# Four of a block's seven pair-product tiles made during the block before, and the tile sum in two halves

### Which function is being tuned?

```python
e = jnp.stack([tbl_0[ids[:, 0]], ..., tbl_38[ids[:, 38]]], axis=1)      # 512 x 39 x 16
x0 = xk = e
for W in (f0, f1, f2):                       # (39*39, 128), (128*39, 128), (128*39, 128)
    z = jnp.einsum('bfd,bgd->bfgd', x0, xk).reshape(b, -1, d)
    xk = jnp.einsum('bpd,pm->bmd', z, W)
    outs.append(xk)
z = jnp.sum(jnp.concatenate(outs, axis=1), axis=-1)                     # 512 x 384
h = jnp.concatenate([z, dense_ctx], axis=1)
h = jnp.maximum(h @ W_top1 + b_top1, 0.0)
h = jnp.maximum(h @ W_top2 + b_top2, 0.0)
y = h @ W_top3
```

### What does the change do?

Of the seven pair products of a block, 0 to 3 instead of 0 and 1 are made in the block before, in its tiles 1 to 3 on GpSimd, and the high half of product 2 goes to ScalarE in tile 3 of that block. Each of the three pieces of `pairs` has a semaphore of its own, and `x0t` is loaded right behind the first piece instead of ahead of the third. The layer-0 steps and the transposes on TensorE stand about one step earlier, with three steps in tile 0 instead of two. GpSimd makes the ten row numbers in one instruction instead of ten, and the gathers stand between its products, without the waits on VectorE's products. Block 1's layer 0 goes unsplit, and block 3's rows are gathered in the first block into the early buffer. VectorE's tile sum becomes two sums over 64 of the 128 columns each, the second one after the next tile's first product.

```diff
-L0_AT = {(0, 7): 0, (0, 9): 1, (1, 1): 2, (1, 3): 3, (1, 5): 4, (1, 7): 6, (1, 9): 5}
-L0_AT_FIRST = {(1, 6): 0, (1, 8): 1, (2, 1): 2, (2, 4): 3, (2, 7): 4, (2, 9): 6, (3, 0): 5}
+L0_AT = {(0, 5): 0, (0, 7): 1, (0, 9): 2, (1, 1): 3, (1, 3): 4, (1, 5): 6, (1, 8): 5}
+L0_AT_FIRST = {(1, 6): 0, (1, 8): 1, (2, 0): 2, (2, 2): 3, (2, 4): 4, (2, 6): 6, (2, 8): 5}
+TURN_AT, TURN_AT_FIRST = (0, 8), (1, 5)
 WARMING = 3
 SPLIT = [2, 3, 4, 5]
 L0_END = 5
 NS = len(SPLIT)
-ZH_AT = {(0, 1): 2, (0, 3): 3, (0, 5): 4, (1, 2): 5}
-ZH_AT_FIRST = {(1, 4): 2, (1, 5): 3, (2, 1): 4, (2, 3): 5}
-assert all(sorted(at.values()) == SPLIT for at in (ZH_AT, ZH_AT_FIRST))
-SUM_AT, SUM_AT_FIRST = (2, 0), (3, 0)
-HIGH_AT = {(2, 2): 0, (2, 4): 1, (3, 0): 2}
+ZH_AT = {(0, 2): 3, (0, 4): 4, (1, 1): 5}
+ZH_EARLY_AT = {(3, 4): 2}
+assert sorted([*ZH_AT.values(), *ZH_EARLY_AT.values()]) == SPLIT
+SUM_AT, SUM_AT_FIRST = (2, 2), (3, 0)
+HIGH_AT = {(2, 4): 0, (3, 0): 1, (3, 2): 2}
 HIGH_AT_FIRST = {(3, 2): 0, (3, 3): 1, (3, 5): 2}
-LOW_AT = {(2, 2): 0, (2, 3): 1, (3, 0): 2}
+LOW_AT = {(2, 3): 0, (3, 0): 1, (3, 1): 2}
 LOW_AT_FIRST = {(3, 1): 0, (3, 2): 1, (3, 3): 2}
-SCALARS_AT = {(2, 3): 0, (2, 5): 1, (3, 2): 2}
+SCALARS_AT = {(2, 2): 0, (2, 3): 1, (3, 1): 2}
 PIECES = [(0, 2), (2, 4), (4, L0T)]
...
-SCR_DMAS, FIRST_DMAS, LOAD_DMAS = 3, 1 + SPT, 1 + SPT * len(PIECES)
+SCR_DMAS = 3
+PIECE_DMAS = [1 + SPT, SPT, SPT]
...
+def in_halves(b):
+    return not isinstance(b, int) or b >= 2
...
             def load_rows(b):
                 sp.wait_ge(scr_written, 16 * SCR_DMAS * (b + 1))
-                for first, end in PIECES:
+                for i, (first, end) in enumerate(PIECES):
                     sp.wait_ge(l0_steps, L0T * (b - 1) + end)
-                    if end == L0T:
-                        sp.wait_ge(tr_done, b)
-                        src = bass.AP(scr_rows.tensor, 0, [[0, SPT], [COLS, F], [1, COLS]])
-                        sp.dma_start(x0t[0:ROWS, :], src).then_inc(loaded, 16)
                     for k in range(SPT):
                         n = min(end, len(range(k, SHIFTS, SPT))) - first
                         src = bass.AP(scr_rows.tensor, (k + SPT * first) * COLS, [[COLS, F], [SPT * COLS, n], [1, COLS]])
-                        sp.dma_start(pairs[F * k:F * k + F, first:first + n, :], src).then_inc(loaded, 16)
+                        sp.dma_start(pairs[F * k:F * k + F, first:first + n, :], src).then_inc(loaded[i], 16)
+                    if i == 0:
+                        if b == 1:
+                            sp.wait_ge(z0_first, L0T)
+                        else:
+                            sp.wait_ge(z0_ready, L0T * (b - 1))
+                        sp.wait_ge(tr_done, b)
+                        src = bass.AP(scr_rows.tensor, 0, [[0, SPT], [COLS, F], [1, COLS]])
+                        sp.dma_start(x0t[0:ROWS, :], src).then_inc(loaded[0], 16)
...
-            def row_numbers(b, at, c):
-                if c == 0:
-                    pool.wait_ge(scr_written, 16 * SCR_DMAS * b)
-                else:
-                    pool.wait_ge(idx_ready, 3 + CH * (b - 3) + c)
-                    pool.wait_ge(acc_steps, (b - 3) * ND + GATHERS_FROM + c)
-                pool.tensor_tensor(idx[:, c:c + 1], ids_sb[:, at(c)], base_sb[:, c:c + 1], ALU.add).then_inc(idx_ready, 1)
+            def row_numbers(b, at):
+                pool.wait_ge(scr_written, 16 * SCR_DMAS * b)
+                pool.tensor_tensor(idx[:, :], ids_sb[:, at], base_sb, ALU.add).then_inc(idx_ready, 1)
...
             def z0(b, k):
-                if k == 0:
-                    pool.wait_ge(loaded, 16 * (FIRST_DMAS + LOAD_DMAS * b))
+                for i, (first, end) in enumerate(PIECES):
+                    if k == first:
+                        pool.wait_ge(loaded[i], 16 * PIECE_DMAS[i] * b)
...
             def block_of(b, ahead, ahead2, gather_ahead, at=None):
                 if ahead:
-                    z0(b + 1, 2)
-                    z0(b + 1, 3)
                     z0(b + 1, 4)
-                    pair_low_part(b + 1, 2)
                     z0(b + 1, 5)
                     pair_low_part(b + 1, 3)
+                if gather_ahead:
+                    row_numbers(b + 3, at)
+                if ahead:
+                    z0(b + 1, 6)
+                if gather_ahead:
+                    pool.wait_ge(idx_ready, b + 4)
                 spread(b, 0)
+                if gather_ahead:
+                    gather(0)
                 if ahead:
                     pair_low_part(b + 1, 4)
-                    z0(b + 1, 6)
-                spread(b, 1)
-                if gather_ahead:
-                    row_numbers(b + 3, at, 0)
+                if gather_ahead:
+                    gather(1)
                 if ahead:
                     pair_low_part(b + 1, 5)
-                for c in range(CH):
-                    if c == 2:
-                        spread(b, 2)
-                    if c == 6:
-                        spread(b, 3)
-                    if c == 8 and ahead2:
-                        z0(b + 2, 0)
-                    if c == 9 and gather_ahead:
-                        pool.wait_ge(idx_ready, 3 + CH * (b + 1))
-                    if c == 9 and ahead2:
-                        z0(b + 2, 1)
-                    if gather_ahead:
-                        if c < CH - 1:
-                            row_numbers(b + 3, at, c + 1)
-                        gather(c)
+                if gather_ahead:
+                    gather(2)
+                spread(b, 1)
+                if gather_ahead:
+                    gather(3)
+                if ahead2:
+                    z0(b + 2, 0)
+                if gather_ahead:
+                    gather(4)
+                spread(b, 2)
+                if ahead2:
+                    z0(b + 2, 1)
+                if gather_ahead:
+                    gather(5)
+                if ahead2:
+                    z0(b + 2, 2)
+                if gather_ahead:
+                    gather(6)
+                if ahead2:
+                    z0(b + 2, 3)
+                if gather_ahead:
+                    gather(7)
+                spread(b, 3)
+                if gather_ahead:
+                    gather(8)
+                if ahead2:
+                    pair_low_part(b + 2, 2)
+                if gather_ahead:
+                    gather(9)
...
-            def finish_tile(b, t):
+            def sum_half(t, first, end):
+                terms = parts[:, t % 2, :, :].rearrange("p k (j m i) -> p m (k j) i", m=M, i=2)
+                return dve.tensor_reduce(cur1[:, t % 2, first:end], terms[:, first:end, :, :], AX.XY, ALU.add)
+            def finish_first_half(b, t):
                 T = b * TILES + t
                 dve.wait_ge(act_prods, b * NA + A_OFF[t + 1])
                 dve.wait_ge(acc_steps, b * ND + D_OFF[t + 1])
                 if t >= 2 or not starts(b):
                     dve.wait_ge(g2_done, T - 1)
-                dve.tensor_reduce(cur1[:, t % 2, :],
-                                  parts[:, t % 2, :, :].rearrange("p k (j m i) -> p m (k j) i", m=M, i=2),
-                                  AX.XY, ALU.add).then_inc(c1_ready, 1)
+                sum_half(t, 0, M // 2)
+            def finish_second_half(t):
+                sum_half(t, M // 2, M).then_inc(c1_ready, 1)
...
                         if (t, n) == (0, 0):
                             low_part(b, TILES - 1)
+                        if n == 0 and (t or not starts(b)):
+                            finish_second_half((t - 1) % TILES)
                         if ahead:
                             if (t, n) == (SUM_AT_FIRST if starts(b) else SUM_AT):
                                 sum_cur0(b + 1, at)
                             low_at = LOW_AT_FIRST if starts(b) else LOW_AT
                             if (t, n) in low_at:
                                 low_part(b + 1, low_at[t, n])
-                    finish_tile(b, t)
+                    finish_first_half(b, t)
...
-                        zh_at = ZH_AT_FIRST if starts(b) else ZH_AT
-                        if ahead and (t, n) in zh_at:
-                            pair_high_part(b + 1, zh_at[t, n])
+                        if ahead and not starts(b) and (t, n) in ZH_AT:
+                            pair_high_part(b + 1, ZH_AT[t, n])
+                        if ahead2 and (t, n) in ZH_EARLY_AT:
+                            pair_high_part(b + 2, ZH_EARLY_AT[t, n])
                         if t == 0 and n == 0:
                             high_part(b, 3)
-                        if t == 0 and n == 2:
+                        if t == 0 and n == 1:
                             scalars(b, 3)
...
-                if k in SPLIT and not starts(b):
+                if k in SPLIT and in_halves(b):
                     i = SPLIT.index(k)
-                    pe.wait_ge(z0h_ready, (b - 1) * NS + i + 1)
-                    pe.wait_ge(z0l_ready, (b - 1) * NS + i + 1)
```

(144 more changed lines are left out.)

### What did one profiled run look like?

One profiled execution on the slowest core, in us unless ns is written; L12 is line 12 of the kernel. 1 busy time (PEld: TensorE's weight loads), 2 busy tenths in 40 slices (PEclk: granted clock), 3 DMA queues, 4 the chain that ended last, 5 costly groups with the idle time before them and its releaser, 6 DMA issues. The chain is left out here.

```text
span 720.5 us, 11962 instructions
## 1 busy us (share of the span) xinstructions
PE 647.5 (90%) x2571; PEld 473.9 (66%) x2571; DVE 537.1 (75%) x1152; ACT 524.1 (73%) x1846; POOL 451.6 (63%) x537
## 2 busy tenths in 40 slices
PE   0789899999999898989899999979898999989988
PEld 0257677676767676767677676757676777765663
DVE  1556769697878787887969697867879696988880
ACT  2157678787888787777788787857777787887762
POOL 6857976868595868686776859485867635101330
PEclk9989999999999999999999999999999999999999
DMA  7551321222222130413022222203130230301000
GB/s 200 119 115 55 60 64 44 61 52 61 52 40 74 36 78 10 97 15 88 18 63 49 60 52 60 53 10 101 11 89 18 64 91 0 106 1 40 30 1 0
DMA packets 58221, 40.29 MB, mean 56 GB/s; under 512 B 36625, under 2 KB 41055, under 8 KB 58202
## 3 DMA queue, kind: packets, MB, share of 16 engines
q1 hardware_dynamic: 52376, 38.73, 21.7%
q0 software_dynamic: 5120, 1.29, 2.1%
q10 hardware_dynamic: 706, 0.06, 0.1%
HBM read 38.13 MB, written 1.94 MB: 56 GB/s over the span
## 5 line engine op out<-in xcount | busy, mean ns | idle before, releaser
L607 ACT ACTIVATE parts<-psa,x0c 128x128 f32<-128x128 f32 x1536 | 440.6, 409 | 101.4 <-PE psa L756 101.1
L503 DVE SCALAR_TENSOR_TENSOR parts<-psd,x0c,parts 128x128 f32<-128x128 f32 x960 | 266.6, 343 | 107.7 <-PE psd L756 65.2
L485 DVE TENSOR_REDUCE cur<-parts 128x128 f32<-128x3072 f32 x64 | 214.6, 3353 | 25.1 <-ACT parts L607 16.7
L752 PE MATMUL psa<-w1h,x1h 128*128 128x512 f32 x384 | 177.4, 462 | 11.8 <-ACT parts L607 9.6
L333 POOL DMA_INDIRECT emb<-tables,idx x140 | 135.5, 968 | 45.3 <-POOL idx L329 25.0
L756 PE MATMUL psa<-w1h,x1l 128*128 128x512 f32 x384 | 152.8, 398 | 0.0
L753 PE MATMUL psa<-w1l,x1h 128*128 128x512 f32 x384 | 152.8, 398 | 0.0
L341 POOL TENSOR_TENSOR pairs<-x0t,pairs 117x512 f32<-117x512 f32 (+1 forms) x105 | 133.8, 1292 | 7.8 <-DMA pairs<-x_rows 7.0
L752 PE MATMUL psd<-w1h,x1h 128*128 128x512 f32 (+1 forms) x256 | 104.9, 410 | 32.7 <-DVE parts L503 32.5
L752 PEld LDWEIGHTS psa<-w1h,x1h 128*128 128x128 f32 x384 | 72.8, 190 | 46.7 <-ACT parts L607 20.8
L756 PE MATMUL psd<-w1h,x1l 128*128 128x512 f32 (+1 forms) x256 | 98.0, 383 | 0.0
(11 more groups left out here) (82 smaller groups left out, 537.6 us busy)
## 6 DMA issues: line engine op xcount, KB each, us to landing
pairs<-x_rows SPq DMA_DIRECT2D x113, 156.0 KB
pairs<-x_rows SPq DMA_DIRECT2D x30, 234.0 KB
x0t<-x_rows SPq DMA_DIRECT2D x16, 234.0 KB
emb<-tables,idx POOLq DMA_INDIRECT x140
x_rows<-emb SPq DMA_DIRECT2D x14, 72.0 KB
wt_sb<-w_top SPq DMA_DIRECT2D x1, 768.0 KB, 7.3
parts<-w SPq DMA_DIRECT2D x1, 704.0 KB, 4.7
x_rows<-emb SPq DMA_DIRECT2D x14, 40.0 KB
```

Source lines behind the costliest of these rows:

```text
L485: dve.tensor_reduce(cur1[:, t % 2, :], parts[:, t % 2, :, :].rearrange("p k (j m i) -> p m (k j) i", m=M, i=2), AX.XY, ALU.add).then_inc(c ...
L503: op = dve.scalar_tensor_tensor(acc, y[:, M * j:M * j + M], x0c[:, t, GF * g + j:GF * g + j + 1], acc, ALU.mult, ALU.add)
L607: op = act.activation(lanes(dst, j), y[:, M * j:M * j + M], ACT.Copy, scale=x0c[:, t, GF * g + j:GF * g + j + 1])
L752: pe.matmul(y[:, 0:n], hi, w1h[:, c], start=True, stop=False)
```

### How fast was the old version?

| what | value |
|---|---|
| median of the runs | 726.49 us |
| the profiled execution | 722.3 us, span 720.5 us |
| TensorE matmul busy | 647.5 us (90%) |
| TensorE weight load busy | 473.9 us (66%) |
| VectorE busy | 537.1 us (75%) |
| ScalarE busy | 524.1 us (73%) |
| GpSimd busy | 451.6 us (63%) |
| granted TensorE clock, mean | 0.991 |
| row writes of three blocks begin at | 321.64, 360.19, 399.07 us |
| row writes 3 to 16 (x14) begin at | 51.0 to 558.4 us |

### What was predicted before the run?

TensorE was taken to bound steady blocks, with short waits on other engines. Of at most 4.5 us a block removable, 1.6 was counted; 15 blocks give 24 us, from 726.5 to 703 us, between 685 and 722.

### Faster or slower?

The edit saved 3.5% of the run time.

The changed kernel takes 700.2 us (699.09 to 700.62) against 726.06 us, a ratio of 0.9645 with a 95% interval of 0.9624 to 0.9665: 3.55% faster. Forecast were 703 us, between 685 and 722. One of the four runs of the kernel before took 2229.46 us; without it their median would be 725.63 us.

What follows compares the result with a forecast made beforehand.

Steps and rivals of the forecast that it cites:

- two waits of TensorE's weight loads: Steady blocks, 100 to 620 us: weight loads idle 42.7 us for psd banks, 18.1 for psa; at most 4.5 a block removable.
- 1.6 us a block, 24 us in all: Steady blocks: the part of 4.5 us a block expected back; over 15 blocks, from 726.5 to 703 us.
- each cause pays by itself: Halves start the next tile's first product some 1.6 us earlier; early products end ScalarE's 2.5 us a block wait.
- the products had to be made in the block before: GpSimd: products 0 to 3 made a block earlier end ScalarE's 2.5 us a block wait and most psa waits.
- off the path: GpSimd: single row numbers fall away, but not on the path that bounds the kernel; no gain given.
- a layer-0 step moved into tile 0 is only a shift: TensorE, tile 0: taking a layer-0 step and the transposes from tile 1 only moves time; no size given.
- the ring of row writing and loading: GpSimd's gathers among products: late x0t or pairs loads stall TensorE 1 us a block, 742 us; slower by over 2%: 0.08.
- the strongest way to the other side: Main risk of a slower kernel: GpSimd's new order closes row writing and loading into one ring, 742 us.

### Why the forecast time was right, and where its steps were not

**The main cause.** The gain comes from two parts of the change: GpSimd's gathers no longer wait for VectorE's products, and the tile sum is made in halves. The rest of the change cost a little. A steady block shows it step by step. It took 38.62 us in the kernel before, 37.97 us without those waits, 36.82 us with the sum in halves as well, 36.97 us with everything else of the change except the new places of the layer-0 steps, and 37.30 us, the changed kernel, with these too. The halves alone are a loss: with them and the waits kept, the kernel before (the old order of GpSimd's work) took 735.72 us (1.0196 of the kernel before, a block 40.8 us), and with them and without the waits 688.05 us (0.9539). In the new order, which has no such waits, the sum made whole again took 732.15 us (1.0137), with a block of 39.26 us, so that the halves are worth 1.96 us a block there. The new order with the waits put back was not run; that it would lose by them too is inferred from the old order.

**Right: which waits they are. Wrong: how much of them could come back.** The prediction put 4.5 us a block on two waits of TensorE's weight loads, and called that the most that the change could remove: for psd banks, which VectorE empties and which its 3.35 us sum held up, and for psa banks, which ScalarE empties and which its waiting for pair products held up. After the change the psd wait of the weight loads fell from 42.7 us in 520 to 21.7 in 500, and the psa wait left the list. The tiles of the last block, which have no layer-0 work and gain from the sum alone, went from 8.39 to 7.39 us. But the next weight load can wait while the matmul ahead of it still runs, and its wait is then longer than TensorE's pause. Against the 60.8 us of the weight loads, the matmuls at the same two places of the kernel before waited 33.3 us in 520, 2.5 us a block, and in a whole block TensorE was without a matmul for 2.33 us; that is about what could come back.

```profile
PE psd L752 <- DVE parts L503: 25.1, 26, 1.2
...
PE psa L752 <- ACT parts L607: 8.2, 12, 3.2
```

**Right in size, partly by luck: 1.6 us a block, 24 us in all.** The steady block gave 1.32 us, and thirteen of them would give 17.2. All blocks together gave 29.5 us of the profiled span, above all because two things came on top; the remaining 4 us lie in the first two and the last two blocks. The last three tiles gave 3.0 us. And blocks 9 to 11 of the kernel before were longer than its steady blocks, by 0.4, 0.3 and 4.2 us; in block 11 a gather began 3.30 us late, for no reason that the profile names:

```profile
470.93 0.98 POOL L333 DMA_INDIRECT emb<-tables,idx  x1 [3.30 <-issue]
```
```profile
480.00:481.00 1.00, 0.00 (x0) 0.00 (x0) 0.00 (x0) 1.00 (x5) 1.00 (x2) 1.00 0.52 61
481.00:482.00 1.00, 0.61 (x2) 0.52 (x3) 0.54 (x3) 1.00 (x6) 1.00 (x2) 0.55 0.58 60
482.00:483.00 1.00, 1.00 (x4) 0.81 (x3) 0.59 (x3) 1.00 (x4) 1.00 (x1) 0.50 0.00 0
```

(the kernel before: GpSimd's timeline, and by stretch the busy times of PE, PEld, DVE, ACT and POOL and the granted clock). With GpSimd on the path, that delay went through to TensorE, whose clock then fell to half: tile 0 took 13.92 us instead of 11.14, and tile 1 11.73 instead of 10.29. It is no accident of one execution: before the same gather, the 137th of 160, GpSimd stood 2.80 to 3.30 us in all four kernels with the old order. In the two without the waits on VectorE the block kept its length. In the changed kernel it stood 1.87 us before the 157th, and every block from 1 to 13 takes 37.3 us. Against all this, 7.7 us were lost before the first sum. The prediction had none of these terms, and that they nearly cancel is luck.

**Wrong: that each cause pays by itself.** The prediction added the gain of the halves to that of the early products. They do not add: the halves alone cost 2.2 us a block, as the gathers wait for products of VectorE that a split sum puts later; TensorE then pauses 2.11 us, and 1.6 of the 2.2 us are the half clock (0.50) that follows. The new order without the halves costs 0.64 us a block against the kernel before.

**Wrong: that the products had to be made in the block before.** The prediction read the 2.5 us a block that ScalarE stands before the high halves (its copies of the pair products) as a matter of where the products stand. It was a matter of what held GpSimd: the trace listed 79.9 us of its row numbers waiting for VectorE's products from 100 to 620 us, and the prediction called the row numbers off the path. With those waits removed and nothing else changed, the kernel took 710.58 us (0.9858), the wait of the high halves fell to 0.2 us in 500 and tile 0 from 11.14 to 9.29 us, as in the changed kernel (9.23). The fastest kernel of all, 0.9539, has no early product.

**Wrong: that a layer-0 step moved into tile 0 is only a shift.** It gave some of the gain back. The first step of the next block's layer 0, two groups earlier than before, overwrites `ps0` and waits until VectorE has read the low part of tile 3 out of it. With the steps at their old places a block of the changed kernel took 36.97 instead of 37.30 us, and with the sum whole 38.28 instead of 39.26.

**Did not come: the ring of row writing and loading** that the strongest way to the other side feared. In the changed kernel GpSimd stood 7.3 us before its pair products in the whole execution, 6.6 of them for rows.

**Open.** Why the first tile is later in the new order was not taken apart. The first tile sum starts at 57.0 to 58.7 us in the four kernels with the new order and at 50.5 to 53.2 in the four with the old one. Of the 7.7 us, 3.8 lie ahead of the first tile's first product, which starts at 42.36 us instead of 38.55; but in the kernels with the old order it starts anywhere from 38.55 to 42.92 us. From there to the first sum it is 16.1 to 19.8 us in the new order and 9.0 to 12.3 in the old one. In the changed kernel ScalarE stands 4.11 and 3.05 us there, and the profile names no releaser beyond "issue" for the first of the two; the granted clock is at 0.50 for 10.2 us, against 6.8 in the kernel before. Nor was it taken apart why the new order with the old layer-0 places is still behind the old order without GpSimd's waits, by 0.31 us a block with the sum whole (38.28) and by 0.15 with halves (36.97).

### What carries over to other kernels?

When an engine off the critical path is slow because it waits, ask first who makes it wait: here a wait on VectorE's products, put ahead of the gathers, bound GpSimd to another engine's schedule. Removing that one line took 0.65 us off a block, and moving the work a block earlier on top of that took off nothing more. The halves, which shorten one engine's blocking instruction, paid only once GpSimd no longer waited for that engine's products; try two such changes together as well as apart, since one of them alone may read as a loss. Before a step is moved earlier, look at who still reads the buffer that it overwrites.

### What did the runs show of the hardware that was not expected?

With the sum in halves and nothing else changed, TensorE paused 2.11 to 2.13 us in tile 0 of eleven of the blocks 2 to 13. Ten of these pauses were followed by about 3.5 us at half the granted clock (0.50). After the eleventh the clock stayed at 1.00, and that block was 1.6 us shorter. Pauses of its matmuls of 1.2 us, one in each steady block of the kernel before, left the clock at 1.00, and so did those of 1.53 us in blocks 2 to 13 of the changed kernel with the sum whole.

VectorE's sum over 1536 elements took 1.75 us against 3.35 us for 3072, so that splitting it costs 0.14 us.
